# Second attention of a two-layer transformer in matrix products of 64 rows

### What does this kernel compute?

```python
def taylor_exp(x):   # d = 16
    ...
    x2 = (x[..., :, None] * x[..., None, :]).reshape(*x.shape[:-1], d * d) / r2
    ...
    return jnp.concatenate([ones, x / rrd, x2 / rd], axis=-1)
...
q = (hidden_states @ Wq).reshape(b, l, N_HEADS, FEAT_DIM).transpose(0, 2, 1, 3)
k = (hidden_states @ Wk).reshape(b, l, N_HEADS, FEAT_DIM).transpose(0, 2, 1, 3)
v = (hidden_states @ Wv).reshape(b, l, N_HEADS, V_DIM).transpose(0, 2, 1, 3)
qf = taylor_exp(q)
kf = taylor_exp(k)
A = jnp.einsum('bhnf,bhmf->bhnm', qf, kf)
A = jnp.tril(A)
y = jnp.einsum('bhnm,bhme->bhne', A, v)
z = 1.0 / (jnp.einsum('bhlf,bhlf->bhl', qf, jnp.cumsum(kf, axis=2)) + EPS)
y = y * z[..., None]
out = y.transpose(0, 2, 1, 3).reshape(b, l, N_HEADS * V_DIM) @ Wo
```

### What was edited?

The scores' products take 64 rows instead of 32: each block has its own queries, copied by VectorE into one of six buffers `QT` with all but one head of four in 64 rows set to zero by a mask column (`QM` now has four columns). The values of a pass are formed in two halves of 64 rows, two heads side by side on different rows, with the scores of a later pass and one filler piece between the halves. The fillers are formed in pairs of products of 64 rows on different rows, to the two halves of `G`, in two turns (the second waits for the first by `u_turn`); `project_pair` and `sums_pair` have the form of `values_pair`, with the output weights and with the ones matrix. Value tiles are formed two at a time, in the odd blocks alone. A block's fillers are dealt out by a table, `inserted`.

```diff
-    Q1 = [at(f"Q1{i}", 4 * 512, BF16, R_TU + 8192 + 4096 * i) for i in range(NT)]
+    Q1 = [at(f"Q1{i}", 2 * 512, BF16, R_TU + (8192, 10240, 12288, 20480)[i]) for i in range(NT)]
+    QT = [at(f"QT{i}", 512, BF16, R_TU + (14336 + 1024 * i if i < 4 else 22528 + 1024 * (i - 4)))
+          for i in range(6)]
...
+        def qt(b):
+            return QT[b % 4 if b < 16 else 4 + b % 2]
+        def queries1(e, b):
+            qc, p = BLOCK[b]
+            q0 = (p // 4) * 512
+            e.tensor_scalar_mul(qt(b)[:, :], Q1[qc][:, q0:q0 + 512], QM[:, p % 4:p % 4 + 1]).then_inc(u_q, 1)
...
                 if j < 4:
-                    for s in range(2):
-                        q0 = (2 * s + j // 2) * 512
-                        i = e.tensor_scalar_mul(Q1[tc][:, q0:q0 + 512], px, QM[:, s:s + 1])
-                    i.then_inc(j_dve, 1)
+                    q0 = (j // 2) * 512
+                    e.tensor_copy(Q1[tc][:, q0:q0 + 512], px).then_inc(j_dve, 1)
...
+                if g == 23:
+                    e.drain()
+                    for b in range(3):
+                        queries1(e, b)
...
-        def pieces_by(b, k):
+        def inserted(b):
             n = FIRST[b + 1] - FIRST[b]
-            total = 8 if b < 16 else 16 if b in SUMS or b in OGRP else 0
-            if n == 4:
-                return (0, 0, 4, 8)[k]
-            at = k - k % 2 if n > 8 else k
-            return min(total, -(-total * max(0, at - 1) // max(1, n - 3)))
+            if b == 0:
+                return {3: 1}
+            if b < 16:
+                return {2: 3, 3: 3, 4: 4, 5: 3, 6: 3} if b % 2 else {}
+            if b not in SUMS and b not in OGRP:
+                return {}
+            if n == 12:
+                return {k: 2 for k in range(2, 10)}
+            return {k: 2 if k % 3 == 1 else 1 for k in range(2, 14)}
...
+        def values_pair(e, pool, n):
+            tc, x0 = 2 + n // 4, (n % 4) * 128
+            for turn in range(2):
+                if turn == 1:
+                    e.wait_ge(u_turn, n + 1)
+                for c in range(NFC):
+                    for o in range(2):
+                        r = 64 * ((turn + o) % 2)
+                        m = e.matmul(pool[:, o * 512:(o + 1) * 512],
+                                     XL[tc][r:r + 64, c * 512 + x0:c * 512 + x0 + 128],
+                                     WV1[o][r:r + 64, c * 512:(c + 1) * 512],
+                                     start=(c == 0 and turn == 0), stop=(c == NFC - 1 and turn == 1))
+                    if c == NFC - 1 and turn == 0:
+                        m.then_inc(u_turn, 1)
+                    if c < NFC - 1 or turn == 0:
+                        yield
+            m.then_inc(jf_mm, 2)
+            yield
...
         def att1_pe(e):
             def scores(i):
                 b, kt = STEP[i]
                 qc, p = BLOCK[b]
-                t, s = p // 4, p % 2
+                t = p // 4
                 off = max(0, kt - 4 * qc) * 128
-                q0 = (2 * s + t) * 512
                 if i >= 2:
                     e.wait_ge(u_sq, i - 1)
+                if kt == 0:
+                    e.wait_ge(u_q, b + 1)
                 for aa in range(2):
-                    r = row_a(p) + 64 * aa
+                    r = 64 * aa
                     m = e.matmul(S[:, (i % 2) * 1024 + aa * 512 + off: (i % 2) * 1024 + aa * 512 + 512],
-                                 K1[r:r + 32, t * T + kt * 128: t * T + kt * 128 + 128],
-                                 Q1[qc][r:r + 32, q0 + off:q0 + 512], start=True, stop=True)
+                                 K1[r:r + 64, t * T + kt * 128: t * T + kt * 128 + 128],
+                                 qt(b)[r:r + 64, off:512], start=True, stop=True)
                 m.then_inc(u_s, 1)
 
-            def values(i):
+            def values(i, second):
                 b, kt = STEP[i]
                 qc, p = BLOCK[b]
                 off = max(0, kt - 4 * qc) * 128
-                if kt >= 4 * qc:
+                if second:
+                    e.wait_ge(u_half, i + 1)
+                elif kt >= 4 * qc:
                     e.wait_ge(u_msk, 4 * b + kt - 4 * qc + 1)
                 else:
                     e.wait_ge(u_sq, i + 1)
-                if kt == 0 and b == 1:
-                    e.wait_ge(j_prc, 1)
-                if kt == 0 and 1 <= b <= 16:
-                    e.wait_ge(jf_ev, b)
-                if kt == 0 and b >= 2:
-                    e.wait_ge(u_po, b - 1)
-                    if b - 1 in OGRP:
-                        tc, groups = OGRP[b - 1]
-                        e.wait_ge(u_add, 8 * tc + groups[-1] + 1)
-                    elif b - 1 in SUMS:
-                        e.wait_ge(y_w, SUMS[b - 1] + 1)
+                if kt == 0 and not second:
+                    if b == 1:
+                        e.wait_ge(j_prc, 1)
+                    if b % 2 == 0 and 2 <= b <= 16:
+                        e.wait_ge(jf_ev, b)
+                    if b >= 2:
+                        e.wait_ge(u_po, b - 1)
+                        if b - 1 in OGRP:
+                            tc, groups = OGRP[b - 1]
+                            e.wait_ge(u_add, 8 * tc + groups[-1] + 1)
+                        elif b - 1 in SUMS:
+                            e.wait_ge(y_w, SUMS[b - 1] + 1)
                 for aa in range(2):
-                    m = e.matmul(G[b % 2][:, aa * 512 + off:(aa + 1) * 512], v1_weights(kt, p, aa),
-                                 P1[i % 4][:, aa * 512 + off:(aa + 1) * 512],
-                                 start=(kt == 0), stop=(kt == 4 * qc + 3))
-                m.then_inc(u_pv, 1)
+                    r = 64 * ((aa + kt + second) % 2)
+                    m = e.matmul(G[b % 2][:, aa * 512 + off:(aa + 1) * 512], v1_weights(kt, p, aa)[r:r + 64, :],
+                                 P1[i % 4][r:r + 64, aa * 512 + off:(aa + 1) * 512],
+                                 start=(kt == 0 and not second), stop=(kt == 4 * qc + 3 and second))
+                m.then_inc(u_pv if second else u_half, 1)
 
...
             def fill(b):
                 pool = G[(b + 1) % 2]
...
                             m = e.matmul(pool[:, p * 16:p * 16 + 16], WV1[p // 4][:, w0:w0 + 128],
                                          XSB[:, c * 16:c * 16 + 16], start=(c == 0), stop=(c == NFC - 1))
                     m.then_inc(j_pre, 1)
-                if b < 16:
-                    tc, j = 2 + b // 8, 4 + b % 8
-                    if b > 0:
-                        e.wait_ge(u_po, b)
-                    x0 = ((j - 4) // 2) * 128
-                    for c in range(NFC):
-                        m = e.matmul(pool[:, 512:1024], XL[tc][:, c * 512 + x0:c * 512 + x0 + 128],
-                                     WV1[j % 2][:, c * 512:(c + 1) * 512],
-                                     start=(c == 0), stop=(c == NFC - 1))
-                        if c < NFC - 1:
-                            yield
-                    m.then_inc(jf_mm, 1)
                     yield
+                elif b < 16 and b % 2:
+                    e.wait_ge(u_po, b)
+                    yield from values_pair(e, pool, b // 2)
                 if b in SUMS:
                     e.wait_ge(u_po, b)
-                    yield from norm_pe(e, SUMS[b])
+                    yield from sums_pair(e, SUMS[b], pairs_ahead(b))
                 if b in OGRP:
                     tc, groups = OGRP[b]
                     e.wait_ge(u_po, b)
                     if groups[0] == 0:
                         e.wait_ge(d_wo1, 16)
                         e.wait_ge(u_nrm, (15, 16, 24)[tc])
-                    for j, fc in enumerate(groups):
-                        yield from project(e, pool[:, j * 512:(j + 1) * 512], tc, fc)
+                    yield from project_pair(e, pool, tc, groups[0], pairs_ahead(b))
+            e.wait_ge(j_act, len(QKV) // 2 - 1)
+            e.wait_ge(j_dve, len(QKV) // 2 - 1)
+            e.wait_ge(y_w, 8)
+            scores(0)
             e.wait_ge(j_act, len(QKV) // 2)
             e.wait_ge(j_dve, len(QKV) // 2)
-            e.wait_ge(y_w, 8)
-            scores(0)
             scores(1)
             for b in range(NB):
                 pieces = fill(b)
-                done = 0
+                plan = inserted(b)
                 for k in range(FIRST[b + 1] - FIRST[b]):
                     i = FIRST[b] + k
+                    count = plan.get(k, 0)
+                    if i > 0:
+                        values(i - 1, False)
                     if i + 2 < len(STEP):
                         scores(i + 2)
+                    if count > 0:
+                        next(pieces)
                     if i > 0:
-                        values(i - 1)
-                    while done < pieces_by(b, k):
+                        values(i - 1, True)
+                    for _ in range(count - 1):
                         next(pieces)
-                        done += 1
                 for _ in pieces:
```

(80 more changed lines are left out.)

### Where does the old version spend its time?

One profiled execution on the slowest core, in us unless ns is written; L12 is line 12 of the kernel. 1 busy time (PEld: TensorE's weight loads), 2 busy tenths in 40 slices (PEclk: granted clock), 3 DMA queues, 4 the chain that ended last, 5 costly groups with the idle time before them and its releaser, 6 DMA issues.

```text
span 2206.1 us, 33332 instructions; the slowest of 8 cores (2180.0 to 2206.1 us)
## 1 busy us (share of the span) xinstructions
PE 2068.5 (94%) x11464; PEld 894.2 (41%) x11464; DVE 884.3 (40%) x1194; ACT 1103.5 (50%) x1213; POOL 183.7 (8%) x296
## 2 busy tenths in 40 slices
PE   3999899889989999999999999999999999999999
PEld 1444444444433344444444443323223444444444
DVE  4555767666655640111111266634444331111111
ACT  1398898899889241222313127888893321001100
POOL 1111112221212000000000000000000000110001
PEclk8999999999989999999999999999999999999999
DMA  8346546674656655656574401212011944954437
GB/s 100 66 133 178 139 133 169 183 188 142 195 180 206 163 127 145 148 147 140 153 153 96 77 1 31 66 39 40 16 35 35 121 64 71 144 76 76 71 53 110
DMA packets 311726, 243.11 MB, mean 110 GB/s; under 512 B 207760, under 2 KB 273296, under 8 KB 311440
## 3 DMA queue, kind: packets, MB, share of 16 engines
q0 software_dynamic: 112448, 147.87, 32.2%
q1 hardware_dynamic: 199120, 93.12, 17.3%
HBM read 270.83 MB, written 25.69 MB: 134 GB/s over the span
## 4 chain that ended last, share of the span: by engine, by line
PE 77%; ACT 8%; DMA 3%; DVE 3%; issue 3%; DVEq 1%; ACTq 0%; SPq 0%; POOL 0%; POOLq 0%
PE S L1687 15%; PE G L1218 10%; PE S L1206 10%; PE G L1713 7%; PE G L820 6%; PE G L1467 6%; ACT P L945 6%; PE G L845 4%; PE S L1442 4%; PE S L796 3%; PE G L1423 2%; ACT PA L1536 2%; PE S L1174 2%; PE G L1489 1%; PE S L1311 1%
## 5 line engine op out<-in xcount | busy, mean ns | idle before, releaser
L945 ACT ACTIVATE P<-S,NEGC 128x1024 bf16<-128x1024 f32 x512 | 543.6, 1112 | 67.6 <-PE S L796 59.7
L820 PE MATMUL G<-P,V 64*128 64x512 bf16 x2040 | 392.8, 385 | 49.2 <-ACT P L945 40.4
L1536 ACT ACTIVATE PA<-S,CB 128x1024 bf16<-128x1024 f32 (+1 forms) x320 | 297.8, 987 | 56.4 <-PE S L1442 53.5
L1725 ACT ACTIVATE MASK<-S 128x512 bf16<-128x512 f32 x96 | 57.4, 598 | 365.1 <-PE S L1687 365.0
L1230 ACT ACTIVATE HID<-S,B 128x512 bf16<-128x512 f32 x128 | 86.9, 686 | 281.9 <-PE S L1206 281.6
L820 PEld LDWEIGHTS G<-P,V 64*128 64x128 bf16 x2040 | 124.6, 93 | 250.5 <-issue 222.8
L1218 PE MATMUL G<-HID,W2S 128*128 128x512 bf16 x1024 | 221.7, 379 | 4.5 <-ACT HID L1230 4.5
L1206 PE MATMUL S<-XL,W1S 128*128 128x512 bf16 x1024 | 222.5, 379 | 0.2 <-issue 0.2
L796 PE MATMUL S<-QP,KP 64*128 64x512 bf16 x1024 | 204.9, 383 | 1.1 <-PEq L537 1.1
L1687 PE MATMUL S<-XL,WGS 128*128 128x512 bf16 x768 | 182.8, 381 | 3.0 <-DMA WUS<-wu 2.8
L1467 PE MATMUL G<-PA,V 128*128 128x512 bf16 (+3 forms) x640 | 176.2, 358 | 6.8 <-DVE PA L1585 4.4
(11 more groups left out here) (183 smaller groups left out, 2023.8 us busy)
## 6 DMA issues: line engine op xcount, KB each, us to landing
WSL<-w POOLq DMA_DIRECT2D x128, 512.0 KB, 5.4
W1S<-w1b SPq DMA_DIRECT2D x32, 1024.0 KB, 5.4
W2S<-w2b SPq DMA_DIRECT2D x32, 1024.0 KB, 6.7
WGS<-wg POOLq DMA_DIRECT2D x12, 1024.0 KB, 9.0
WDS<-wd POOLq DMA_DIRECT2D x16, 768.0 KB, 8.6
WUS<-wu POOLq DMA_DIRECT2D x11, 1024.0 KB, 13.5
RB<-rden SPq DMA_DIRECT2D x64, 128.0 KB, 4.3
w1b<-WTB POOLq DMA_DIRECT2D x32, 256.0 KB, 3.6
```

Of the source, the lines that this page charges most:

```text
L820: m = e.matmul(G[b % 2][:, aa * 512:(aa + 1) * 512], V0[r:r + 64, v0:v0 + 128], P[i % 4][r:r + 64, aa * 512:(aa + 1) * 512], start=(kt == ...
L945: e.activation(P[i % 4][:, :], S[:, (i % 2) * 1024:(i % 2) * 1024 + 1024], AF.Exp, bias=NEGC[pr % 2][:, 0:1]).then_inc(s_exp, 1)
L1536: e.activation(P1[i % 4].rearrange("p (a f) -> p a f", a=2)[:, :, off:512], S[:, (i % 2) * 1024:(i % 2) * 1024 + 1024].rearrange("p (a f) ...
```

### What were the times without the change?

| what | value |
|---|---|
| time before, median of 3 runs | 2205.0 us (2204.48 to 2209.01) |
| profiled execution, its own time | 2207.6 us |
| its span, slowest core | 2206.1 us |
| spans of the 8 cores | 2180.0 to 2206.1 us |
| mean granted TensorE clock of the cores | 0.982 to 0.991 |
| TensorE busy | 2068.5 us (94%) |
| ScalarE busy | 1103.5 us (50%) |
| VectorE busy | 884.3 us (40%) |

### What was predicted before the run?

ScalarE's squares set the second attention's floor, with TensorE keeping it from that floor; idle time of 56 less 37 us gives 19 us, taken as 18: 2187 us forecast, between 2176 and 2198 us.

### What happened to the run time?

Faster: a run takes 0.76% less time than it did.

The changed kernel takes 2192.86 us (median) against 2205.0 us: ratio of the executions 0.9924, 95% interval 0.9904 to 0.9944, so 0.6 to 1.0% faster. (The quotient of the two medians by themselves is 0.9945, just outside that interval; the size is that uncertain.) Measured again in a later series, where the kernel before took 2211.92 us, it took 2196.35 us: ratio 0.9918 (0.9885 to 0.9952). Executions in which one die ran at a lower clock than the other are left out of the ratios.

What follows compares the result with a forecast made beforehand.

Steps and rivals of the forecast that it cites:

- The main cause: Second attention on TensorE: about 0.1 us lost at each change between 32 and 128 rows; 0.21 us a pass, 67 us over 320 passes.
- Two 64-row products side by side: TensorE: two products advance it by 0.21 us; a pass costs three pairs, about 0.65 us, and fillers cost the same.
- The wait of the second half for the first: Values on TensorE: if each wait adds about 0.25 us, the gain is lost plus some 10 us, 2215 us; slower 0.06.
- The size: ScalarE's idle time in the second attention: 56 less 37 us gives a gain of 19 us, taken as 18 us.
- The yardstick of the first attention: First attention leaves ScalarE idle 67.6 us beside 543.6 us busy, 12.4%; of the second's 297.8 us that is 37 us.
- The step that failed: Second attention: VectorE gains one masking per block, off the path.
- the odd ones, where fillers crowd: Early odd blocks stay tight: three or four filler pairs a pass make 1.3 to 1.5 us of TensorE against 1.11 us.

### Why was the prediction right, and where it missed?

**The main cause.** The kernel became faster because TensorE no longer changes the number of rows of its products within a pass. Each such change costs about 0.1 us: in the kernel before, a pair of scores in 32 rows held TensorE for 0.32 us and a pair of values in 128 rows for 0.54 us, where products that follow others of their shape cost 0.215 us a pair in 64 rows (0.43 us for two of 128). A pass with two pieces of filler fell from 1.29 to 1.08 us on TensorE. ScalarE can start a square every 1.00 us, so TensorE, which had been late by 0.29 us in such a pass, is late by 0.08 us; in a pass with one piece, by the same prices 1.08 us before and 0.86 us after, it is no longer late at all. In the last eight blocks the squares of unmasked passes behind the first started 1.14 us apart on the mean before and 1.06 us after. With the values alone put back to 128 rows, and the new order and table of fillers kept, the second attention took 371.3 us instead of 346.9, and the kernel 1.0062 times the time before instead of 0.9918. With the scores alone in 32 rows it was 1.0228 times, a pass at full clock again 1.29 us, though there up to 46 of the 63.7 us that the stage lost can be the lower clock's. With the fillers alone in 128 rows the stage took 397.7 us. The clock is not the cause: 20.5 us of the stage were at its lower level before as after.

The Trainium skill, "TensorEngine Tiling (Array Packing)", section Key Properties, states that changing the tiling mode, and not only the tile, drains TensorE. The runs agree in that every change between 32, 64 and 128 rows costs time, about 0.1 us each; that the cause is a drain they do not show.

**Two 64-row products side by side.** The prediction said that twice the number of products at half the rows costs the same time, by the first attention's 0.21 us a pair. The pairs of values, scores and fillers of the second attention went at 0.215 us each. Right.

**The wait of the second half for the first.** It was named as the strongest way to a slower kernel, 0.25 us in passes without fillers. It did not reach the end. In passes with two pieces the second half starts 0.65 us after the first, whose products are recorded with 0.40 us, and every pair still follows the one before after 0.215 us. In the passes without fillers of the 12-pass blocks, ScalarE sets the pace: in the middle of those blocks the squares start 1.00 us apart in both kernels.

**The size.** A gain of 18 us was forecast: ScalarE's idle time should fall by 19 us, from 56.4 us to 37 us, the 12.4% of its busy time that the first attention leaves. The ratio makes the kernel's gain 16.8 us (12.3 to 21.2 of 2205), and the medians make it 12.1 us in the first series and 15.6 in the later one. So the total came out near, but the sum behind it did not, and that it agrees so well is partly luck. In the terms of that sum (median of the 8 cores), the idle time before the squares fell from 56.9 to 49.5 us, 7.4 us instead of 19, and the busy time from 297.7 to 293.8 us, where it was to stay: it is the union of records that overlap when squares follow closely, and they do so more often now. The stage is 11.3 us shorter, not 18. Nor was the busy time ScalarE's floor, since the 1.11 us recorded for a square is not the 1.00 us after which the next can start. The yardstick of the first attention was too cautious in one place and too hopeful in another: by the time from one square's end to the next one's start, unmasked passes gained 22.7 us, and the masked passes at the ends of blocks lost 6.9 us.

**The step that failed.** The prediction put VectorE off the path, and among the early blocks looked only at the odd ones, where fillers crowd. These became 3.8 us shorter. The 8 short blocks between them grew from 28.7 to 38.8 us in total. The copy of two value tiles, 1.23 us instead of 0.69 us for one, waits for the last filler, and the mask of a pass stood behind it on VectorE, so TensorE waited 1.26 us for the mask. With only that copy moved behind the mask, the short blocks took 34.7 us instead of 39.1, the time at the lower clock fell from 18.8 to 3.4 us, and the stage from 346.9 to 339.8 us; a short block at full clock took 4.19 us instead of 4.71, so not all of it is the clock. My first explanation, that the scores are issued after the values that wait for the mask, was wrong: with the scores issued first the short blocks stayed at 40.4 us, and the kernel took 0.9979 times the time before. The remaining 6 us over the kernel before in the short blocks is not settled; the trace shows the short block's own mask behind the same copy, and this was not tried without it.

**What else moved.** The kernel gained somewhat more than the stage's 11.3 us. The change also shortened the way into the second attention, which the prediction did not count. TensorE, before and after, from its last projections to the first scores:

```profile
1310.37 1.89 PE L1306 MATMUL S<-XL,WQ 128*128 128x512 bf16 x8
1314.20 0.55 PE L1442 MATMUL S<-Q,K 32*128 32x512 bf16 x4 [1.94 <-DVE Q L1355]
```

```profile
1287.01 1.89 PE L1308 MATMUL S<-XL,WQ 128*128 128x512 bf16 x8
1288.83 0.39 PE L1526 MATMUL S<-QT,K 64*128 64x512 bf16 x2
```

The first scores had waited 1.94 us for VectorE's two masked copies of the last queries; now they wait for no copy of the last queries. From the first projection of queries to the first square it took 59.6 us on every core before and 57.6 us on every core after, 2.0 us less; the experiments have 57.6 us too. What is left over, 3.5 us by the ratio, can't be told from chance: from the first to the last exponential, the unchanged first attention took 608 to 618 us by core in the kernel before and 607 to 619 us after, and some cores of either have 14 to 24 us at the lower clock in its last 75 us.

### What carries over to other kernels?

If small and large contractions alternate on TensorE, count the changes of row count in a pass and give each the 0.1 us measured here; to split the large ones into halves and to pad the small ones with zero rows, so that all have one shape, cost no TensorE time here, where the halves run side by side (0.215 us a pair). It pays only where TensorE sets the pace, and all of the interleaved work has to take the shape: one kind left out (values, scores or fillers) brought more than the whole gain back. What pace the other engine can keep is read from the distance of the starts where nothing holds it up, not from the recorded length of one instruction. When fillers are dealt out anew, look at the copy that follows them: put it behind the masks or other short steps for which the main chain waits.

### What did the runs show of the hardware that was not expected?

With the scores in 32 rows, half of the rows that the changed kernel uses, the granted clock fell to its lower level (1.2 GHz) for 110.9 us of 410.6 us, although TensorE's busy time in the records was 228.94 of 240 us in the later blocks (clock 0.86); the changed kernel was recorded busy for less there, 191.30 of 210 us, and had 0.99. The kernel before, with 32-row scores among 128-row products, had 20.5 us of it. By its records alone TensorE looked no less busy; what the chip saw less of was not isolated. The Trainium skill, "TensorE: Matmul & The Clock Gate", section What's actually happening, says that the clock is set by how busy TensorE has been; the first 16 blocks agree: TensorE waited 1.26 us for the mask of an odd block's last pass, and with the copy moved that wait is gone (one of 1.01 us is left), and so are most stretches at the lower level.

The changed kernel's squares were recorded slightly longer: mean 1002 ns against 987 ns. They are not slower. In a block without fillers of the kernel before, eight full squares in a row are recorded with 1.107, 1.115, 1.123 and so on to 1.165 us, each 8 ns longer than the one before, while their starts stay 1.00 us apart; the next block does the same again. The changed kernel has more such rows of squares, so the recorded lengths add up to 320.1 us instead of 315.8 (median of the cores), while the starts in such a row are still 1.00 us apart.
